# The second sweep of a graph kernel: two upper blocks of the next row under each row's chain, columns by twos between the rest

## What was changed

In the second sweep, from row 4 on, the loads of a step r are ordered anew. While the chain of row r runs, the first two upper blocks of row r-1 are worked on; then two column blocks of column r+1, two upper blocks of row r-1, and so on; the last upper block of the step is (r-1, r), which needs the chain of row r. In the last step (r = 1) the first four blocks of column 1 are appended to the column blocks of column 2, and the last three follow the upper block (0, 1). Before, rows 3, 2 and 1 had their upper blocks in one run and then the column blocks, and only the upper blocks of row 0 alternated with column blocks, one by one. The last eleven column blocks, (5,1) to (7,1) and column 0, are the same in both. VectorE's counts and sums are put in the new order.

```diff
-def last_blocks(nb):
-    double = [(0, col) for col in range(nb - 1, 0, -1)]
-    single = [(down, 2) for down in range(6, nb)] + [(down, 1) for down in range(1, 5)]
-    blocks = []
-    while double:
-        blocks += double[:1] + single[:1]
-        double, single = double[1:], single[1:]
-    return blocks + [(down, 1) for down in range(5, nb)]
+def step_blocks(r, nb):
+    last = nb - 1
+    double = [(r - 1, col) for col in range(last, r, -1)]
+    single = [(down, r + 1) for down in range(r + 1, nb)]
+    if r == 1:
+        single += [(down, 1) for down in range(1, 5)]
+    blocks, double = double[:2], double[2:]
+    while single or double:
+        blocks += single[:2] + double[:2]
+        single, double = single[2:], double[2:]
+    blocks.append((r - 1, r))
+    return blocks + ([(down, 1) for down in range(5, nb)] if r == 1 else [])
...
-    for row in range(last - 3, 0, -1):
-        first = last - 1 if row == last - 3 else last
-        blocks += [(1, row, col) for col in range(first, row, -1)]
-        blocks += [(1, down, row + 1) for down in range(row + 1, nb if row > 1 else 6)]
-    blocks += [(1, *block) for block in last_blocks(nb)]
+    blocks += [(1, last - 3, last - 1), (1, last - 3, last - 2)]
+    for r in range(last - 3, 0, -1):
+        blocks += [(1, *block) for block in step_blocks(r, nb)]
     return blocks + [(1, down, 0) for down in range(nb)]
...
+            for r in range(LAST - 3, 0, -1):
+                pair = acc[(r - 1) % 2]
+                pe.wait_ge(agg3_kept, 2 * (LAST - 1 - r))
+                for i, (row, col) in enumerate(step_blocks(r, NB)):
+                    if i == 0:
+                        stream((1, row, col), both(pair, True), {2: lambda: x2_turn(r), 3: lambda: counts(r)})
+                    elif i == 1:
+                        stream((1, row, col), both(pair), {1: lambda: h2_turn(r), 2: lambda: g2_product(r)})
+                    elif col > row:
+                        if col == r:
+                            g2_kept(r)
+                        stream((1, row, col), both(pair))
+                        summed[r - 1] = pairs[0]
+                    else:
...
+                        down_column(row, col, between)
...
+            for r in range(LAST - 3, 0, -1):
+                x2_sum(r)
+                pending = []
+                for i, (row, col) in enumerate(step_blocks(r, NB)):
+                    if i == 0:
+                        count((1, row, col), (0,))
+                        y_and_norm(r)
+                        count((1, row, col), (1,))
+                        norm_last(NB + LAST - r)
+                        count((1, row, col), (2, 3))
+                    elif i == 1:
+                        take_counts(r)
                         count((1, row, col))
```

More of the change, by code:

```diff
@@ L411, in _ @@
                    {0: lambda: h2_turn(LAST - 2), 1: lambda: g2_product(LAST - 2)})
[L412 to L446, removed]
+            g2_kept(LAST - 2)
@@ new lines, in _ @@
+            stream((1, LAST - 3, LAST - 2), both(one))
+            summed[LAST - 3] = pairs[0]
+            for r in range(LAST - 3, 0, -1):
[12 more added lines that the diff above has]
+                    else:
+                        if (row, col) == (1, 1):
+                            g2_kept(1)
+                        between = {}
+                        if (row, col) == (5, 1):
+                            between = {2: lambda: x2_turn(0), 3: lambda: counts(0)}
+                        if (row, col) == (6, 1):
+                            between = {3: lambda: h2_turn(0)}
+                        if (row, col) == (7, 1):
+                            between = {1: lambda: g2_product(0)}
+                        down_column(row, col, between)
@@ L475, in norm_last, with count @@
                                                in1=spread(rstd[:, :]), op0=ALU.max, op1=ALU.mult).then_inc(h_ready, 1)
-            def count(key):
+            def count(key, some=range(PAIRS)):
                 row = key[1]
-                for c in range(PAIRS):
+                for c in some:
                     load, done = PAIRS * LOAD[key] + c, PAIRS * TALLY[key] + c
@@ L574, in _ @@
             count((1, LAST - 2, LAST - 1))
[L575 to L580, removed]
-                        count((1, row, col))
[L582 to L605, removed]
+            x2_sum(LAST - 2)
@@ new lines, in _ @@
+            y_and_norm(LAST - 2)
+            take_column(LAST - 1, LAST - 1)
+            norm_last(NB + 2)
+            take_counts(LAST - 2)
+            take_column(LAST, LAST - 1)
+            count((1, LAST - 3, LAST - 1))
+            count((1, LAST - 3, LAST - 2))
+            for r in range(LAST - 3, 0, -1):
[10 more added lines that the diff above has]
+                        take_counts(r)
+                        count((1, row, col))
+                    elif col > row:
+                        count((1, row, col))
+                        for block in pending:
+                            take_column(*block)
+                        pending = []
+                    elif (row, col) == (5, 1):
+                        x2_sum(0)
+                        y_and_norm(0)
+                        take_column(5, 1)
+                        norm_last(NB + LAST)
+                        take_counts(0)
+                    elif (row, col) in ((6, 1), (7, 1)):
+                        take_column(row, col)
+                    else:
+                        for block in pending[:-1]:
+                            take_column(*block)
+                        pending = pending[-1:] + [(row, col)]
+                for block in pending:
+                    take_column(*block)
```

## What the kernel has to compute

```python
deg = jnp.maximum((adj != 0).astype(jnp.float32).sum(-1), 1.0) ** -0.5
h = jnp.maximum(_layernorm(x), 0.0)
x1 = jnp.tanh(jnp.concatenate([adj @ h, h], axis=1) @ W[0])      # product 1
x2 = jnp.tanh(jnp.concatenate([adj @ x1, x1], axis=1) @ W[1])    # product 2
x = x + x2
h2 = jnp.maximum(_layernorm(x), 0.0)
x = x + jnp.maximum((h2 - deg[:, None] * (adj @ h2)) @ W3 + b, 0.0)   # product 3
```

## Baseline

| | |
|---|---|
| median of three runs | 1434.0 us (1432.29 to 1434.72) |
| the profiled execution | 1433.87 us, span 1432.1 us |
| TensorE matmul busy | 1405.1 us, 98% |
| VectorE busy | 711.7 us, 50% |
| loaded and stored | 542.04 MB, mean 379 GB/s |
| loads of `adj` | 512 of 1024 KB, median 12.3 us from issue to landing |

### One profiled run, no edit

One profiled execution on the slowest core, in us unless ns is written; L12 is line 12 of the kernel. 1 busy time (PEld: TensorE's weight loads), 2 busy tenths in 40 slices (PEclk: granted clock), 3 DMA queues, 4 the chain that ended last, 5 costly groups with the idle time before them and its releaser, 6 DMA issues.

```text
span 1432.1 us, 11886 instructions
## 1 busy us (share of the span) xinstructions
PE 1405.1 (98%) x4976; PEld 554.8 (39%) x4976; DVE 711.7 (50%) x495; ACT 77.7 (5%) x118; POOL 37.6 (3%) x25
## 2 busy tenths in 40 slices
PE   6999999999999999999999999999999999999996
PEld 3433333433433343444433443434434433433332
DVE  5322423625905556849725563827527825543234
ACT  2200000000000000000001110000000000000000
POOL 2100000000000000000000000000000000000020
PEclk9999999999999999999999999999999999999999
DMA  9999999999969978949966999999899999999997
GB/s 369 420 422 421 421 421 421 422 390 422 421 268 411 415 316 360 421 157 380 361 231 257 391 400 392 365 358 422 343 382 421 373 346 423 420 421 409 404 422 319
DMA packets 76996, 542.04 MB, mean 379 GB/s; under 512 B 9360, under 2 KB 9360, under 8 KB 11408
## 3 DMA queue, kind: packets, MB, share of 16 engines
q1 hardware_dynamic: 76032, 541.10, 92.8%
q10 hardware_dynamic: 912, 0.20, 0.1%
HBM read 539.16 MB, written 2.10 MB: 378 GB/s over the span
## 4 chain that ended last, share of the span: by engine, by line
PE 93%; DMA 6%; DVE 1%; issue 0%; ACT 0%; POOL 0%; DVEq 0%; POOLq 0%
PE acc L210 60%; PE side L210 28%; DMA ring<-in_adj 5%; PE prod L268 2%; PE turned L262 1%; PE side L294 1%; PE acc L303 0%; PE prod L279 0%; DMA xres<-in_x 0%; PE side L303 0%; ACT cat L628 0%; POOL rstd L699 0%; DVE square L542 0%; DVE centred L539 0%; DVE xres L545 0%
## 5 line engine op out<-in xcount | busy, mean ns | idle before, releaser
L210 PE MATMUL acc<-ring,cat 128*128 128x512 f32 (+1 forms) x2752 | 915.4, 596 | 3.5 <-ACT cat L628 1.8
L487 DVE SCALAR_TENSOR_TENSOR tally<-ring,tally 128x2048 uint8<-128x2048 f32 x248 | 568.4, 2292 | 143.1 <-DMA ring<-in_adj 132.1
L210 PEld LDWEIGHTS acc<-ring,cat 128*128 128x128 f32 (+1 forms) x2752 | 362.9, 165 | 531.8 <-issue 522.4
L210 PE MATMUL side<-ring,cat 128*64 128x512 f32 (+1 forms) x1728 | 432.8, 595 | 2.9 <-DMA ring<-in_adj 2.8
L210 PEld LDWEIGHTS side<-ring,cat 128*64 128x64 f32 (+1 forms) x1728 | 145.5, 144 | 263.0 <-issue 257.2
L530 DVE TENSOR_TENSOR partial<-partial,side 128x512 f32<-128x512 f32 x35 | 24.0, 687 | 164.4 <-PE side L210 164.4
L484 DVE TENSOR_SCALAR tally<-ring 128x2048 uint8<-128x2048 f32 x8 | 9.8, 1227 | 121.4 <-DMA ring<-in_adj 121.3
L699 POOL TENSOR_TENSOR rstd<-var,minus_half 128x8 f32<-128x8 f32 x16 | 26.2, 1637 | 1317.7 <-DVE var L468 1317.7
L508 DVE TENSOR_TENSOR pre<-acc,partial 64x512 f32<-64x512 f32 x14 | 9.6, 689 | 98.1 <-PE acc L210 97.9
L500 DVE TENSOR_TENSOR pre<-acc,partial 64x512 f32<-64x512 f32 x12 | 8.3, 688 | 73.8 <-PE acc L210 73.6
L655 ACT ACTIVATE act_t<-pre 128x512 f32<-128x512 f32 x8 | 5.0, 629 | 530.4 <-DVE pre L500 530.4
(11 more groups left out here) (51 smaller groups left out, 178.1 us busy)
## 6 DMA issues: line engine op xcount, KB each, us to landing
ring<-in_adj SPq DMA_DIRECT2D x512, 1024.0 KB, 12.3
xres<-in_x SPq DMA_DIRECT2D x8, 256.0 KB, 16.1
out<-xres SPq DMA_DIRECT2D x8, 256.0 KB, 16.4
w<-in_w ACTq DMA_DIRECT2D x6, 16.0 KB, 8.3
w<-in_w ACTq DMA_DIRECT2D x2, 32.0 KB, 8.0
bias<-in_b ACTq DMA_DIRECT2D x1, 32.0 KB, 12.7
```

The source lines that it names most:

```text
L210: return nc.tensor.matmul(out, weights, ring[:, n % RING, s, half * HALF:(half + 1) * HALF], start=start, stop=False, skip_group_check=True)
L487: nc.vector.scalar_tensor_tensor(out=tally[:, row], in0=tiles, scalar=0.0, in1=tally[:, row], op0=ALU.not_equal, op1=ALU.add).then_inc(cou ...
```

## On the chip

The edit cost 0.69% of the run time.

The changed kernel takes 1443.66 us, median of six runs (1443.22 to 1444.63), against 1434.03 us for the kernel before: a ratio of 1.0069 with a 95% interval of 1.0056 to 1.0082, or 9.6 us slower. The profiled execution has a span of 1441.4 us against 1432.1 us. TensorE's busy time is the same (1405.4 us against 1405.1 us) and so are the bytes. What grew is idle time of TensorE.

The account below looks back on a forecast made before the run. TensorE sets the second half's pace, but loads bound the end: 61.5 loads, 153 us, plus 1.96 us make 155 us against TensorE's 141 us. Waits of 14 us replace 2.8 us, 11 us more: 1446 us, range 1441 to 1453 us.

Parts of the forecast that it names:

- the lead: Loads landed but unused when the ring is last full: put at 10.5; at 9.6 13.5 us more waiting, at 11 10 us.
- That nothing is won by the chains' new place: Second sweep: each row's chain hides under upper blocks, but TensorE was already filling that time, so no gain.
- That what moves is the end: After the last pair of upper blocks: 72 loads remain, 155 us of loading against 141 us of TensorE.
- The size: At the end, TensorE waits 14 us for loads in place of 2.8 us: 11 us more.
- TensorE's own work behind the last pair: After the last upper pair: 17 x 7.02 + 13.93 = 133.3 us, plus 7.7 us of small products: 141 us.
- The rival to the mechanism: From the experiments, under the chains: slots held by VectorE stop loads; without its counting 1434 to 1438 us; no chance given.
- The strongest way to the other side: At the end: slower column-block drain or larger lead, loads keep up: 1431 to 1434 us; faster 0.03, within 0.2% 0.07.

## Looking back

### Why the prediction was right, and which steps of it were not

The prediction said 1446 us, slower, because TensorE would run short of loads at the end. The direction and the mechanism held: 1443.66 us were measured, and the waits for the ring's loads rose from 2.8 us to 11.5 us, which is 8.7 us of the 9.3 us that the span grew.

**The main cause of the measured outcome.** The new order of the last step (row 1's chain and the upper blocks of row 0) leaves too many column blocks for the time after the ring of 13 loads is full for the last time. An upper block (one above the diagonal) takes TensorE 13.93 us and a column block 7.02 us, while the four loads of either take 9.95 us. So upper blocks fill the ring, and once it is full their surplus is lost; column blocks empty it. What the traces show from the last full ring to the end of the last matmul, in us (TensorE's own work is the time less the waits):

| kernel | ring full at | loads still to use | time | TensorE's own work | waits for loads |
|---|---|---|---|---|---|
| before | 1335.48 | 44 | 87.7 | 84.9 | 2.8 |
| changed | 1276.63 | 72 | 155.9 | 144.4 | 11.5 |
| changed, but the upper blocks behind row 1's chain spread out to the end | 1193.01 | 104 | 236.0 | 227.3 | 8.7 |
| changed, but four column blocks moved from behind the last pair of upper blocks to under row 1's chain | 1305.75 | 56 | 116.3 | 113.4 | 2.9 |

In each some 11 loads lay ready at that moment, and the loads needed 7 to 14 us to come back to full rate; counted back from the last landing at 2.49 us a load, the lead was 9.6 to 10.2 loads. So the time is that of the loads still missing. With the four column blocks moved back the kernel took 1432.55 us, against 1443.66 us: the loss is gone. With the whole last step put back and all other steps new it took 1431.93 us; with the last step alone made new, 1445.4 us.

The chain's two upper blocks, worked on at a full ring, held the loads to 301 GB/s where four column blocks under the chain let them move 407 GB/s. In the changed kernel that lag did not set the end, because the ring was full again at 1276.63 us: kernels with 254, 301 and 313 GB/s under the chain all reached the end of the last pair with 451.4 to 451.6 loads landed, and waited 10.8, 11.5 and 11.5 us. But a second floor lies close behind. With the upper blocks behind the chain spread out, the full ring at the chain's end is the last one, and the kernel still took 1440.12 us, 6.6 us over before. So the order behind the chain is worth about 3 us, and the rest of the loss goes only with the column blocks moved under the chain. No run put column blocks under the chain and left six behind the last pair; by the sum from the last pair that order would lose as much, which is not shown.

**That nothing is won by the chains' new place.** The argument was that TensorE had no idle time there, and it had none. But a small amount was won all the same: with the new order in the three earlier steps and the old last step the kernel took 1431.93 us against 1433.52 us, 1.6 us less. The trace of row 1's chain has a possible reason: its four groups of small products (two turns, the counts, the product with W3) took 0.44, 0.44, 0.38 and 0.89 us between upper blocks and 0.59, 0.59, 0.48 and 1.09 us between column blocks, 0.6 us less per chain. Three chains make 1.8 us. But in the profiled execution TensorE came to row 1's chain only 0.8 us earlier (1164.07 against 1164.89 us), so the rest is not accounted for, and the interval of the 1.6 us reaches from 0.3 to 3.0. No run changed this alone.

**That what moves is the end.** The prediction counted from the last pair of upper blocks, where 72 loads remain, and this was the right place: it is where the ring is full for the last time. From there to the last matmul's end it forecast 155 us, and the trace has 155.9 us (1276.63 to 1432.53); it put 10.5 landed loads at the start, and counted back from the last landing at 2.49 us a load the trace gives 72 less (1430.56 - 1276.63) / 2.49, that is 10.2. The same sum fits a kernel that it was not made for: with four column blocks moved under the chain, 13 column blocks and an upper block follow the last pair, 112.9 us with the small products, and 56 loads less 10.2 take 116.0 us with the last one's matmuls, so 3.1 us of waits; 2.9 us were measured. What the prediction did not see is the second floor, the full ring at the end of row 1's chain: with five upper and ten column blocks behind the chain evened out up to the last upper block, 6.6 us of loss remained.

**The size.** 14 us of waiting were forecast and 11.5 us measured. The term that was off is TensorE's own work behind the last pair: 141 us were forecast, and the trace has 155.9 - 11.5 = 144.4 us. A load that TensorE has to wait for takes 1.94 us for its eight records (their ends are modelled), where one that lies ready takes 7.02 / 4 = 1.76 us, and 21 such waits stand at the end. On the other side TensorE came to the end of the last upper block 3.6 us earlier than before (1331.91 against 1335.48 us), which the prediction had not counted. From there to the last matmul's end it then took 100.6 us in place of 87.7 us: 12.9 us more, less the 3.6 us, are the 9.3 us of the span.

**The rival to the mechanism.** VectorE counts nonzeros in the chain's blocks, and the load queue's waits name it for 26.9 us during row 1's chain. Without the counting in these blocks the kernel took 1443.77 us, the queue waited for TensorE instead, 37 us in that stretch as with the counting, and TensorE waited 11.5 us for loads as with it. The rival falls.

**The strongest way to the other side** had been that the column blocks drain more slowly or that the loads are further ahead. Neither was seen: the six column blocks took 41.35 us, 6.89 us each, and the lead, counted back, was 10.2 loads where 10.5 had been put.

### What to carry to other kernels

Where work limited by loads and work limited by TensorE share one ring, what the loads gain on the TensorE-heavy blocks is kept only up to the size of the ring. So find each moment at which the ring is full and count from it the loads still missing against the compute left. Each such moment gives a floor, the time before which the kernel cannot end; the latest one counts. Here it was 61.8 loads of 2.49 us against 144 us of TensorE from the end of the last pair. A lag of the loads that ends in a full ring costs nothing: with the new order in the three steps before the last only, chains under upper blocks included, the kernel took 1431.93 us against 1433.52 us. Here the TensorE-heavy blocks were best kept for late in the kernel. The Trainium skill (Perfetto Trace Analysis, "Optimization Strategy") says that interleaving regimes with different limits may improve the time; the runs agree only in part, for with the same blocks interleaved by twos the place of four column blocks made 1443.66 or 1432.55 us.

### What the runs showed that was not expected

A wait's named releaser can be replaced without any gain: VectorE held ring slots for up to 9.6 us at a time, and with that gone the load queue waited for TensorE as long in all, 37 us of 40, though at most 4.0 us at a time. And a small group of matmuls put between others costs by its neighbours: the four 128 x 128 turns took 0.44 us between matmuls of 128 output columns and 0.59 us between those of 64.
